# A four-layer graph network on one core: first edges by lanes, edge rows in two parts, columns in PSUM

## The chip, the cores and the metric

The kernel runs on one core of a Trainium2 chip. The metric is the device time of one execution in microseconds (us). The core has five engines that run side by side and meet through semaphores: TensorE (PE, matrix products, with its weight loads shown as PEld), VectorE (DVE), ScalarE (ACT), GpSimd (POOL, which here mostly writes the descriptors of indirect DMAs) and SyncE (SP, which issues plain DMAs).

## The reference

A graph of N = 3125 nodes with 128 features and E = 100000 edges, sorted by their destination, goes through four layers. Each has an edge stage, which reduces messages over the edges of a destination, and a node stage of dense maps. Cut to the edge stages:

```python
# layer 0: a weighted sum over edge_row = src, edge_col = dst
agg = segment_sum(edge_weight[:, None] * x[dst], src)
# layer 1: for each of 4 relations, 4 heads: softmax attention over the edges of that relation
e = leaky_relu(e_src[src] + e_dst[dst]); e_max = max(segment_max(e), 0)
e_exp = where(mask, exp(e - e_max[dst]), 0); out += segment_sum(e_exp / (sum + 1e-8) * h[src])
# layer 2: 8 heads of 16, softmax attention with self loops
w = sum(q[dst] * k[src], per head); agg = segment_sum(softmax(w) * v[src], dst)
# layer 3: the maximum over the messages of a destination
msgs = z[dst] @ Wd + z[src] @ Ws + edge_weight * ww + bm
agg = segment_max(msgs, dst)
```

## The kernel before, in words

The edges are laid out in 128 lanes (partitions) of T = 784 consecutive edges, so that a lane walks along its edges in order and a running sum, maximum or softmax is started afresh (`keep` 0, `reset` large) at each first edge of a node. What a lane leaves open at its end is merged afterwards (`carry_sums`, line 1467 on). A turn is 28 edges of every lane (BODY), 28 turns in all; a half is 14 edges of every lane (HALF), 56 in all. In each stage the engines run loops of their own, written out by hand; their order is fixed in the code and their meeting points are counts of semaphores. Every stage ends with all engines waiting for one another.

`setup_phase` loads the inputs, clears tables in HBM (28 DMAs of 1792 KB write zeros into `seg_rows`, issued from ACT's queue) and finds the first edge of each node: DVE writes one-hots of the low and high parts of all destinations (lines 433 and 435, 56 times each), PE multiplies them to a histogram (line 379), and after a prefix sum POOL scatters the node rows to their first edges (line 290, 25 indirect DMAs).

`layer0_edges` takes 28 edges of every lane per turn. Of these, 8 columns go by a one-hot over all nodes (line 669, on DVE, 3125 wide, in bf16) and 24 matmuls each into a sum that stays in PSUM (line 744); the others are grouped, summed with matmuls (line 755) and added into four tables by POOL (line 622, 20 indirect DMAs per turn).

`layer1_edges` first makes the destination scores of all edges with scans (line 1377), an addition and a maximum (lines 1380 and 1382). Then, for each half, POOL gathers 14 rows of features per lane (line 1285), ACT sets the relations of a row apart (line 1331), DVE weighs the features (line 1418: `by_head` times `weight`, both in SBUF) and carries the sums along (line 1439, 14 times 512 wide).

`layer2_edges` does the same for layer 2: POOL gathers 14 rows of keys and values (line 1862). DVE carries the query of a destination along the lane with one STT per edge (line 1924; STT is `scalar_tensor_tensor`), multiplies queries and keys (line 1933), reduces over a head (1935), finds maxima and exponentials, multiplies the values (1949) and carries the sums (1961, once per edge). The 1924 steps of a later half stand between the 1961 steps of the present one.

`layer3_edges` gathers 23 of the 28 source rows of a turn by POOL (line 2345) and makes the other 5 (FOUND) on PE: DVE writes 25 one-hots per turn (line 2421), PE multiplies them with the node table in three bf16 parts (line 2391, 150 matmuls per turn, all written out in the loop's body), ACT takes the sum out of PSUM (line 2378, the evict: one per turn), PE transposes it back (line 2397). DVE adds the weighted term (2439) and takes the running maximum (2449), once per edge each. POOL's gathers wait until DVE has used the rows before them.

## Time and profile before

| | us |
|---|---|
| runs | 5534.87, 5536.9, 5552.14 (median 5536.9) |
| the profiled execution | 5543.6 |
| its span, first to last instruction | 5541.9 |
| DVE busy | 3820.9 |
| POOL busy | 3728.7 |
| PE busy | 2066.8 |
| ACT busy | 1630.7 |

No engine is busy for the whole span, and the shares say little by themselves: each of the stages has another engine that its loop waits for. The stages can be told apart by the lines at work in them, and a table of windows over the trace shows each engine's share stage by stage. In the trace, an indirect DMA on POOL is the time in which POOL writes its descriptors, not the time of the transfer.

### The profile page before, as it was taken

How to read it: one execution, taken by the hardware profiler on the slowest of the kernel's cores; microseconds unless marked ns; L12 is line 12 of the kernel's file. 1: busy time of each engine (PE TensorE's matmuls, PEld its weight loads, DVE VectorE, ACT ScalarE, POOL GpSimd, SP SyncE). 2: the span in 40 equal slices, each digit the busy share in tenths (PEclk: the TensorE clock that was granted, in tenths of full speed). 3: DMA queues.
4: the chain of work that ended last, by engine and by line, in shares of the span. 5: the costliest groups of instructions: out<-in, count | busy, mean ns of one | idle time of the engine just before them, and what ended most of it. 6: DMA issues, size and time to landing. Idle time of an engine off the chain costs nothing. (4 is left out here: it accounts for less than half of the span.)

```text
span 5541.9 us, 60851 instructions
## 1 busy us (share of the span) xinstructions
PE 2066.8 (37%) x11608; PEld 1135.7 (20%) x11801; DVE 3820.9 (69%) x9079; ACT 1630.7 (29%) x5124; POOL 3728.7 (67%) x2964
## 2 busy tenths in 40 slices
PE   2699999997600000000030000000004366666665
PEld 1354444443300000000020000000002233333333
DVE  9676666664588788888875666666666566666666
ACT  0333333332338787787720000000002100000000
POOL 0688888887177777777447888888871455555553
PEclk9899999998855555555555555555556687888887
DMA  9555555555336666666635555555542222222222
GB/s 405 149 108 93 101 95 97 101 96 102 103 112 253 234 234 225 244 224 234 249 97 171 168 168 175 175 168 169 176 157 65 77 89 88 87 90 86 89 84 67
DMA packets 282650, 818.58 MB, mean 148 GB/s; under 512 B 62837, under 2 KB 178053, under 8 KB 270386
## 3 DMA queue, kind: packets, MB, share of 16 engines
q1 hardware_dynamic: 99250, 505.87, 25.0%
q0 software_dynamic: 170640, 250.33, 20.6%
q10 hardware_dynamic: 12528, 60.37, 2.7%
q14 instruction: 219, 1.79, 0.1%
q8 instruction: 13, 0.21, 0.0%
HBM read 367.85 MB, written 448.51 MB: 147 GB/s over the span
## 5 line engine op out<-in xcount | busy, mean ns | idle before, releaser
L1862 POOL DMA_INDIRECT arena<-table,arena x784 | 993.2, 1267 | 238.8 <-issue 238.8
L622 POOL DMA_INDIRECT tab<-arena x560 | 990.2, 1768 | 189.1 <-issue 147.0
L2345 POOL DMA_INDIRECT arena<-table,arena x649 | 628.1, 968 | 489.9 <-DVE arena L2439 304.2
L1512 PE MATMUL psum<-ident,arena 128*128 128x128 f32 x15 | 3.7, 428 | 2529.7 <-DVEq L1540 2529.7
L744 PE MATMUL psum<-arena 128*128 128x512 bf16 (+1 forms) x4592 | 927.1, 356 | 6.4 <-issue 0.4
L1285 POOL DMA_INDIRECT arena<-table,arena x588 | 711.2, 1210 | 189.6 <-issue 177.0
L2391 PE MATMUL psum<-arena 128*128 128x128 bf16 (+1 forms) x3969 | 659.5, 324 | 220.6 <-issue 157.5
L1331 ACT ACTIVATE arena<-arena 128x128 f32<-128x128 f32 x1974 | 599.2, 388 | 180.2 <-DVE arena L1439 140.4
L1439 DVE SCALAR_TENSOR_TENSOR arena<-arena 128x512 f32<-128x512 f32 x728 | 544.9, 749 | 13.4 <-issue 1.2
L744 PEld LDWEIGHTS psum<-arena 128*128 128x128 bf16 x4704 | 434.2, 99 | 475.0 <-issue 27.3
L1512 PEld LDWEIGHTS psum<-ident,arena 128*128 128x128 f32 x15 | 2.7, 214 | 2530.3 <-DVEq L1540 2530.0
L2391 PEld LDWEIGHTS psum<-arena 128*128 128x128 bf16 x4050 | 350.1, 106 | 521.4 <-issue 270.5
L1933 DVE TENSOR_TENSOR arena<-arena 128x1792 f32<-128x1792 f32 x56 | 113.4, 2025 | 354.5 <-DMA arena<-table,arena 250.5
L2378 ACT ACTIVATE arena<-psum 128x640 f32<-128x640 f32 x27 | 19.0, 703 | 1047.8 <-DMA arena<-table 979.6
L2449 DVE SCALAR_TENSOR_TENSOR arena<-arena 128x128 f32<-128x128 f32 x784 | 278.2, 355 | 37.1 <-DVE arena L2449 5.6
L779 ACT ACTIVATE arena<-psum 128x387 f32<-128x387 f32 x224 | 98.8, 441 | 696.4 <-POOLq L621 558.6
L680 DVE SCALAR_TENSOR_TENSOR arena<-arena 128x128 f32<-128x128 f32 x784 | 278.8, 356 | 25.4 <-issue 3.6
L1961 DVE SCALAR_TENSOR_TENSOR arena<-arena 128x136 f32<-128x136 f32 x784 | 274.2, 350 | 17.0 <-DVE arena L1954 15.6
L1924 DVE SCALAR_TENSOR_TENSOR arena<-arena 128x128 f32<-128x128 f32 x784 | 269.7, 344 | 16.5 <-issue 8.6
L2421 DVE TENSOR_SCALAR arena<-arena 128x640 bf16<-128x640 f16 x675 | 279.5, 414 | 0.4 <-DMA arena<-table 0.4
L647 DVE SCALAR_TENSOR_TENSOR arena<-arena 128x3 f32<-128x3 f32 x224 | 49.5, 221 | 325.7 <-ACT arena L779 325.7
L2439 DVE SCALAR_TENSOR_TENSOR arena<-edge_w,arena,psum 128x128 f32<-128x128 f32 x135 | 45.9, 343 | 325.3 <-PE psum L2397 325.3
(404 smaller groups left out, 4530.1 us busy)
## 6 DMA issues: line engine op xcount, KB each, us to landing
rows<-arena SPq DMA_DIRECT2D x56, 3808.0 KB
arena<-seg_rows SPq DMA_DIRECT2D x112, 896.0 KB
rows<-arena SPq DMA_DIRECT2D x56, 1008.0 KB
seg_rows<-arena ACTq DMA_DIRECT2D x28, 1792.0 KB
rows<-arena SPq DMA_DIRECT2D x56, 896.0 KB
arena<-table,arena POOLq DMA_INDIRECT x2021
arena<-src_lanes SPq DMA_DIRECT2D x56, 448.0 KB
tab<-arena POOLq DMA_INDIRECT x560
```

Source lines behind the costliest of these rows:

```text
L622: eng.indirect_dma_start(out=m.tabs[j], out_offset=bass.IndirectOffsetOnAxis(ap=idx[g][:, k:k + 1], axis=0), in_=rows[g][:, k, 0:D], in_of ...
L680: eng.scalar_tensor_tensor(out=xr[h][:, j, :], in0=prev, scalar=keeps[:, s:s + 1], in1=xr[h][:, j, :], op0=ALU.mult, op1=ALU.add).then_inc ...
L744: t = eng.matmul(ps[:, c, 0:w], part[n // 2 % PAIRS][:, n % 2, :], hot[n % HOTS][:, lo:lo + w], start=False, stop=False, skip_group_check= ...
L1285: eng.indirect_dma_start(out=feat[k][:, j, :], out_offset=None, in_=m.table1, in_offset=bass.IndirectOffsetOnAxis(ap=idx[k][:, j:j + 1], a ...
L1331: eng.activation(apart[:, t, r * D:(r + 1) * D], feat[k][:, t, 0:D], ACT.Copy, scale=hot[k % 2][:, t, r:r + 1]).then_inc(masked, 1)
L1439: v.put(eng.scalar_tensor_tensor(out=row[:, j, 0:SUM], in0=row[:, j - 1, 0:SUM] if j else old, scalar=keeps[h][:, j:j + 1], in1=apart[:, j ...
L1862: eng.indirect_dma_start(out=kv[k][:, j, :], out_offset=None, in_=m.table2, in_offset=bass.IndirectOffsetOnAxis(ap=idx[k][:, j:j + 1], axi ...
L1961: v.put(eng.scalar_tensor_tensor(out=row[:, j, 0:MAX], in0=row[:, j - 1, 0:MAX] if j else old, scalar=keeps[h][:, j:j + 1], in1=row[:, j, ...
L2345: eng.indirect_dma_start(out=feat[h][:, j, :], out_offset=None, in_=m.table3, in_offset=bass.IndirectOffsetOnAxis(ap=idx[h][:, j:j + 1], a ...
L2391: t = eng.matmul(found[:, c:c + w], part[:, b, :], hot[b][:, c:c + w], start=(b == 0 and p == 0), stop=(b == NB - 1 and p == 2))
L2421: eng.tensor_scalar(hot[b], keys, block_ids[:, b:b + 1], None, ALU.is_equal).then_inc(hot_made, 1)
L2449: eng.scalar_tensor_tensor(out=rows[h][:, j, :], in0=rows[h][:, j - 1, :] if j else rows[1 - h][:, HALF - 1, :], scalar=resets[:, s:s + 1] ...
```

## The change

Preparation. The histogram is gone. PE spreads the first destination of every lane to all lanes, DVE counts for each node how many lanes begin below it, which names the lane in which the node's edges begin; POOL gathers that lane's row of 784 destinations (25 indirect DMAs, from a copy in HBM), and DVE counts in each row the destinations below the node. Only the first 10 of 28 parts of `seg_rows` are cleared in the preparation; the other 36 halves are cleared by SP in turns 0 to 3 of `layer0_edges`, and node rows that belong there are scattered by POOL between its turns 3 and 4.

Layer 0: three of eight one-hots per turn go from DVE to ACT, each in two passes (`Abs` of the distance, then `Relu` of one minus it).

Layer 1: exponentials, weights and 6 of 14 columns of the set-apart features lie in PSUM; the last three edges of a half are weighed by three DVE products of 512 elements instead of ACT copies and the wide product; scores are prepared in quarters, with two maxima (`tensor_tensor`) in place of one reduction.

Layer 2: the queries of a half lie in PSUM, filled by ACT, and one scan of 1920 elements carries them in place of 14 STTs; the product with the values has its exponentials in PSUM.

Layer 3: 6 of 28 rows are found by PE and 22 gathered. PE's 25 blocks are no longer written out in the loop's body but run as one block, an inner loop of seven passes of three blocks, and three more. ACT makes the weighted term in PSUM, DVE adds the gathered rows to a whole half at once and takes the maxima with one scan of 1920 elements; ACT spreads the resets and turns the scanned states back.

Node stages: some additions and subtractions move from DVE to PE and ACT.

```diff
-FOUND = 5
+FOUND = 6
+TOGETHER = 3
+BY_SCALAR = (0, 2, 4)
...
+                for b in range(NB):
+                    if b % BY == 0:
+                        eng.wait_ge(rows_in[b // BY], 16 * BY)
+                    step(eng.tensor_scalar(lane_rows[:, b, :], lane_rows[:, b, :], node_c[:, b:b + 1], None, ALU.is_lt))
+                    last = step(eng.tensor_reduce(within[:, b:b + 1], lane_rows[:, b, :], AX.X, ALU.add))
...
+                with eng.Fori(0, CLEARING) as i:
+                    turn(i)
+                eng.wait_ge(rows_cleared, 16 * 2 * (TURNS - ZEROED))
+                for b in range(NB):
+                    eng.indirect_dma_start(out=m.seg_rows, out_offset=bass.IndirectOffsetOnAxis(ap=m.late_start[:, b:b + 1], axis=0),
+                                           in_=m.xN[:, b, :], in_offset=None).then_inc(late_put, 16)
...
+                def one_hot(i, n):
+                    eng.activation(hot[n % HOTS], m.node_ids, ACT.Abs, bias=marks[:, CENTRED, s:s + 1], scale=-1.0).then_inc(apart, 1)
+                    eng.activation(hot[n % HOTS], hot[n % HOTS], ACT.Relu, bias=m.ones[:, 0:1], scale=-1.0).then_inc(hot_by_scalar, 1)
...
-        ex = [A(RH, COLS) for _ in range(2)]
+        ex = [m.psum[:, h, 0:RH * COLS].rearrange("p (a t) -> p a t", t=COLS) for h in range(2)]
-        weight = A(HALF, H1)
+        weight = [m.psum[:, h, RH * COLS:RH * COLS + APART * H1].rearrange("p (t a) -> p t a", a=H1) for h in range(2)]
...
+                    if step == 0:
+                        ins = eng.tensor_tensor_scan(query, all_keeps[k % 2].rearrange("p f t -> p (f t)"), query, 0.0, ALU.mult, ALU.add)
+                    elif step == 1:
+                        ins = eng.tensor_tensor(prod, by_edge[:, 1:COLS, :], kv[k][:, :, 0:D], ALU.mult)
...
-                    for b in range(NB):
-                        eng.wait_ge(hot_made, i * NB - NB + b + 1)
-                        for p, part in enumerate(parts):
-                            for c, w in CHOPS:
-                                t = eng.matmul(found[:, c:c + w], part[:, b, :], hot[b][:, c:c + w], start=(b == 0 and p == 0),
+                    block_sums(0, 0, first=True)
+                    with eng.Fori(0, (NB - 1) // TOGETHER - 1) as g:
+                        hold(eng, hot_made, i * NB - NB + g * TOGETHER + TOGETHER + 1)
+                        for n in range(TOGETHER):
+                            block_sums(g, 1 + n)
...
+                    eng.tensor_tensor(by_edge[:, 1:n + 1, :], feat[h][:, 0:n, :], by_edge[:, 1:n + 1, :], ALU.add).then_inc(summed, 1)
+                    eng.tensor_tensor_scan(maxima[h].rearrange("p f t -> p (f t)"), resets[h].rearrange("p f t -> p (f t)"),
+                                           msg, -BIG, ALU.add, ALU.max).then_inc(scanned, 1)
```

On DVE in `layer2_edges`, a piece of a half's steps before (1961 carries the sums of this half, 1924 the queries of a later one):

```order
L1933 TENSOR_TENSOR arena<-arena 128x1792
L1158 REGISTER_ALU
L1961 SCALAR_TENSOR_TENSOR arena<-arena 128x136
L1923 REGISTER_ALU
L1924 SCALAR_TENSOR_TENSOR arena<-arena 128x128
L1929 REGISTER_ALU
L1935 TENSOR_REDUCE arena<-arena 128x14x8
```

and the same place of the change (2053 is the scan of the queries, 2056 the product, 2058 the reduction, 2086 the sums):

```order
L2052 REGISTER_ALU
L2053 SCALAR_TENSOR_TENSOR psum<-arena,psum 128x1920
L2086 SCALAR_TENSOR_TENSOR arena<-arena 128x136
L2056 TENSOR_TENSOR arena<-psum,arena 128x1792
L2086 SCALAR_TENSOR_TENSOR arena<-arena 128x136
L2058 TENSOR_REDUCE arena<-arena 128x14x8
```

The small query steps are gone, one scan stands ahead of the product, and the product takes one of its inputs from PSUM.

On ACT in `layer3_edges`, the whole body of the loop over turns before (2370 copies indices for POOL, 2378 is the evict):

```order
L2374 ISA
L2370 ISA
L2370 ACTIVATE arena<-src 128x14
L2376 ISA
L2378 ACTIVATE arena<-psum 128x640
L2370 ISA
L2370 ACTIVATE arena<-src 128x14
```

and of the change (2513 makes the weighted terms, 2526 turns states back, 2519 spreads resets, 2544 is the evict, 2503 copies indices):

```order
L2513 ACTIVATE psum<-edge_w,arena 128x128 x14
...
L2526 ACTIVATE arena<-arena 128x1792
...
L2519 ACTIVATE arena<-reset 128x128x14
L2542 ISA
L2544 ACTIVATE arena<-psum 128x768
L2503 ISA
L2503 ACTIVATE arena<-src 128x14
L2507 REGISTER_ALU
L2513 ACTIVATE psum<-edge_w,arena 128x128 x8
```

The copy of the indices for the first 14 gathers of a turn now stands behind the evict, where it stood ahead of it.

## Rows read from the trace of the kernel before

**Rows 1.** Windows by stage: us; busy (instructions) of PE, PEld, DVE, ACT, POOL; clock; DMA.
```profile
0.00:194.00 194.00, 43.76 (x844) 35.88 (x844) 153.87 (x161) 10.70 (x17) 36.82 (x48) 0.94 0.86 339
194.00:1384.00 1190.00, 1070.80 (x5726) 565.36 (x5838) 762.56 (x2049) 423.23 (x1260) 993.41 (x565) 0.96 0.56 101
...
1524.50:2774.00 1249.50, 0.00 (x0) 0.00 (x0) 1034.95 (x1557) 922.22 (x3091) 937.58 (x785) 0.50 0.60 223
2774.00:2919.50 145.50, 46.04 (x199) 39.85 (x199) 107.08 (x342) 34.70 (x60) 59.05 (x52) 0.57 0.32 97
2919.50:4171.60 1252.10, 0.00 (x0) 0.00 (x0) 826.85 (x2077) 101.61 (x414) 994.15 (x785) 0.50 0.51 169
...
4329.00:5469.00 1140.00, 694.68 (x4104) 374.38 (x4185) 732.31 (x2305) 32.15 (x89) 628.25 (x650) 0.79 0.27 87
```

**Rows 2.** Groups by line, 0 to 194 us: busy, mean ns, idle before and releaser.
```profile
L433 DVE TENSOR_TENSOR arena<-arena 128x1792 bf16<-128x1792 bf16 x56 | 112.9, 2016 | 0.4 <-DVE arena L428 0.4
...
L435 DVE TENSOR_TENSOR arena<-arena 128x350 bf16<-128x350 bf16 x56 | 28.7, 512 | 0.0
L290 POOL DMA_INDIRECT seg_rows<-xN,start x25 | 28.2, 1127 | 148.0 <-DVE arena L463 140.7 <-issue 7.3
...
L471 DVE TENSOR_REDUCE arena<-arena 128x1 f32<-128x784 f32 x1 | 1.0, 969 | 0.0
```

**Rows 3.** Groups by line, 194 to 1384 us (layer 0's edges).
```profile
L622 POOL DMA_INDIRECT tab<-arena x560 | 990.2, 1768 | 189.1 <-issue 147.0 <-DMA tab<-arena 24.9 <-ACT arena L779 11.1
...
L669 DVE TENSOR_SCALAR arena<-arena 128x3125 bf16<-128x3125 f16 x224 | 234.0, 1045 | 0.0
```

**Rows 4.** Groups by line, 1524.5 to 2774 us (layer 1's edges).
```profile
L1285 POOL DMA_INDIRECT arena<-table,arena x588 | 711.2, 1210 | 189.6 <-issue 177.0 <-ACT arena L1331 11.1 <-DVEq L1365 1.4
...
L1433 DVE TENSOR_TENSOR_SCAN arena<-arena 128x240 f32<-128x240 f32 x56 | 36.8, 658 | 1.9
...
L1377 DVE TENSOR_TENSOR_SCAN arena<-keep,arena 128x392 f32<-128x392 f32 x32 | 29.8, 1013 | 8.8 <-DMA arena<-seg_dst 8.7
...
L1382 DVE TENSOR_REDUCE arena<-arena 128x3136 f32<-128x12544 f32 x1 | 22.4, 22361 | 0.0
```

**Rows 5.** Timeline of layer 2's edges: start, duration, engine, line.
```profile
3513.32 0.95 POOL L1862 DMA_INDIRECT arena<-table,arena  x1 [0.30 <-issue]
...
3513.82 2.02 DVE L1933 TENSOR_TENSOR arena<-arena 128x1792 f32<-128x1792 f32 x1 [6.85 <-issue]
3514.57 2.09 POOL L1862 DMA_INDIRECT arena<-table,arena  x1 [0.30 <-issue]
```

**Rows 6.** Groups by line, 2919.6 to 4171.6 us (layer 2's edges).
```profile
L1862 POOL DMA_INDIRECT arena<-table,arena x784 | 993.2, 1267 | 238.8 <-issue 238.8
L1961 DVE SCALAR_TENSOR_TENSOR arena<-arena 128x136 f32<-128x136 f32 x784 | 274.2, 350 | 17.0 <-DVE arena L1954 15.6 <-DVE arena L1961 0.4 <-issue 0.3
```

**Rows 7.** Groups by line, 4329 to 5469 us (layer 3's edges).
```profile
L2391 PE MATMUL psum<-arena 128*128 128x128 bf16 (+1 forms) x3969 | 659.5, 324 | 220.6 <-issue 157.5 <-DVE arena L2421 59.1
L2345 POOL DMA_INDIRECT arena<-table,arena x649 | 628.1, 968 | 489.9 <-DVE arena L2439 304.2 <-issue 184.8 <-ACT arena L2359 0.8
...
L2378 ACT ACTIVATE arena<-psum 128x640 f32<-128x640 f32 x27 | 19.0, 703 | 1047.8 <-DMA arena<-table 979.6 <-PE psum L2391 68.3
```

**Rows 8.** Timeline of ACT in layer 3's edges: its last two evicts.
```profile
5430.46 0.70 ACT L2378 ACTIVATE arena<-psum 128x640 f32<-128x640 f32 x1 [39.12 <-DMA arena<-table]
...
5460.38 0.70 ACT L2378 ACTIVATE arena<-psum 128x640 f32<-128x640 f32 x1 [28.99 <-PE psum L2391]
```

**Rows 9.** Timeline of PE in layer 3's edges, 5385 to 5432 us.
```profile
5392.78 11.57 PE L2391 MATMUL psum<-arena 128*128 128x128 bf16 x76 [0.22 <-issue]
...
5420.27 0.22 PE L2391 MATMUL psum<-arena 128*128 128x128 bf16 x1 [0.34 <-issue]
```

**Rows 10.** Timeline of POOL in layer 3's edges: first and last of 14 gathers.
```profile
5410.22 0.94 POOL L2345 DMA_INDIRECT arena<-table,arena  x1 [3.21 <-DVE arena L2439]
...
5426.80 0.94 POOL L2345 DMA_INDIRECT arena<-table,arena  x1 [0.30 <-issue]
```

More of the change, by code:

```diff
@@ L43 @@
 SRC, CENTRED, TO_SPARE = range(3)
-FOUND = 5
+FOUND = 6
 BATCH = FOUND * P
+TOGETHER = 3
+assert (NB - 1) % TOGETHER == 0
+BY_SCALAR = (0, 2, 4)
+BY_VECTOR = tuple(n for n in range(PLACED) if n not in BY_SCALAR)
+assert all(n < PLACED - HOT_LAG for n in BY_SCALAR)
 assert PLACED % HOTS == 0 and GROUPS % DEEP == 0 and POOLED % TABS == 0 and sum(SIZES) + PER_HALF == HALF and N == 2 * HALF_N + 1
@@ L375, in _ @@
-                with eng.Fori(0, TURNS) as i:
-                    for h in range(2):
-                        eng.wait_ge(hot_made[h], 2 * i + 2)
-                        for j in range(HALF):
-                            t = eng.matmul(ps[:, 7, 0:NB], hot_lo[h][:, j, :], hot_hi[h][:, j, :], start=False, stop=False,
-                                           skip_group_check=True)
-                        t.then_inc(hot_free[h], 1)
-                eng.matmul(ps[:, 7, 0:NB], nul, nul[:, 0:NB], start=False, stop=True).then_inc(deg_done, 1)
@@ L1201, in layer1_edges @@
         ed = A(T, H1)
-        apart = A(HALF, REL * D)
+        apart_sb = A(HALF - IN_PSUM, REL * D)
+        apart = [apart_sb[:, t, :] if t < HALF - IN_PSUM else m.psum[:, 8 - HALF + t, :] for t in range(HALF)]
         feat = [A(HALF, HS) for _ in range(RING - 1)]
@@ L2378, in _, with block_sums @@
                     eng.activation(turned_rows, found, ACT.Copy).then_inc(evicted, 1)
-                    stage(i, 1, i * (HALF - FOUND) + HALF)
+                    next_indices(i, 0, i * HALF + HALF)
+                    scale(i, 1, HALF - FOUND)
+                    turn_back(i, 0)
+                    spread_resets(i + 1, 0)
+                    next_indices(i, 1, i * (HALF - FOUND) + HALF)
+                turn_back(TURNS - 1, 1)
             @block.tensor
             def _(eng):
-                eng.wait_ge(low_made, 2)
+                def block_sums(g, n, first=False, last=False):
+                    for p, part in enumerate(part_cols):
+                        for c, w in CHOPS:
+                            t = eng.matmul(found[:, c:c + w], part[:, bass.ds(g * (TOGETHER * D) + n * D, D)],
+                                           hot_cols[:, bass.ds(g * (TOGETHER * BATCH) + n * BATCH + c, w)],
+                                           start=(first and p == 0), stop=(last and n == TOGETHER and p == 2))
+                    t.then_inc(hot_used, 1)
@@ L2402, in _ @@
                 f = Steps(eng, begun)
-                f.then(eng.memset(rows[1][:, HALF - 1, :], -BIG))
-                eng.engine_nop().then_inc(weighed, 1)
+                for h in range(2):
+                    f.put(eng.memset(resets[h], -BIG))
+                f.then(eng.memset(maxima[1], -BIG))
+                eng.engine_nop().then_inc(found_summed, 1)
                 eng.engine_nop().then_inc(scanned, 1)
+                eng.engine_nop().then_inc(summed, 1)
                 eng.wait_ge(scanned, 1)
@@ L2443, in half @@
[L2443 to L2450 removed]
+                    eng.wait_ge(scaled, 2 * i + h + 1)
@@ L2452, in _ @@
+                    for hot_of in hots[1:]:
+                        one_hot(*hot_of)
                 EARLY = HALF - 1
-                stage(0)
-                half(0, 0, HALF, HALF, [])
+                eng.wait_ge(ids_made, 1)
+                half(0, 0, HALF, HALF, [(1, b) for b in range(EARLY)])
                 split()
-                eng.wait_ge(ids_made, 1)
-                half(0, 1, HALF, HALF, [(1, b) for b in range(EARLY)])
+                half(0, 1, HALF, HALF, [(1, b) for b in range(EARLY, NB)])
@@ L2464, in _ @@
-                half(last, 0, HALF, last * HALF + HALF, [(last, b) for b in range(EARLY, NB)])
+                half(last, 0, HALF, last * HALF + HALF, [])
                 half(last, 1, HALF - FOUND, last * (HALF - FOUND) + HALF, [])
-                eng.wait_ge(scanned, TURNS * BODY + 1)
-                f.then(eng.tensor_copy(m.lane_end[:, 0:D], rows[1][:, HALF - 1, :]))
+                eng.wait_ge(scanned, 2 * TURNS + 1)
+                f.then(eng.tensor_copy(m.lane_end[:, 0:D], maxima[1][:, :, HALF]))
```

705 lines of the change are left out of this document (413 added, 292 removed).

## The prediction

> **What bounds the kernel now.** I read the windows by stage first, since the shares over the whole span mix stages with different limits. They show six stretches [rows 1]: a preparation of 194 us with DVE busy for 154, four edge stages of 1190, 1250, 1252 and 1140 us, and node stages between them. In layers 0, 1 and 2 POOL is the engine to look at: 993, 938 and 994 us busy. Then the groups by line, stage by stage. POOL's indirect DMAs have idle time ahead of them that is almost all "issue" [rows 3, 4, 6]: nothing else holds them up, so POOL with its gaps fills the stage (layer 2: 993.2 + 238.8 = 1232 of 1252). In layer 3 that is not so: POOL waits 304 us for DVE, PE has its own idle time, and no engine is busy for more than 732 of 1140 us [rows 1, 7]. Here the timelines tell what ends last.
>
> **Why POOL is slow in layers 1 and 2.** In the timeline a gather takes 0.95 us with DVE idle; the next but one, which starts during a wide product of DVE (2.02 us, both inputs in SBUF), takes 2.09 [rows 5]. The mean is 1.267 us in layer 2 and 937.58 / 785 = 1.194 in layer 1 [rows 1, 6]. So POOL loses 784 x (1.267 - 0.95) = 249 us in layer 2 and 784 x (1.194 - 0.95) = 191 us in layer 1 to what DVE does beside it. That is all that could be won there by POOL alone.
>
> The Trainium skill, SBUF — State Buffer, § Who interferes with whom, has it that a DVE instruction with at most one SBUF input, outside the two-port modes, does not contend with GpSimd; that is the rule by which the columns in PSUM would help. The same section infers that a `tensor_tensor`, which takes only the read side of the shared ports, does not hold up descriptor generation, and by that the wide products were never the cause. The trace is against the second: 2.09 beside the product, 0.95 without [rows 5].
>
> **Preparation.** Gone: 112.9 + 28.7 = 141.6 us of one-hots on DVE, for which POOL's first scatter waits (140.7) [rows 2]. New on the same path: a comparison and a reduction over 25 x 128 = 3200 elements, at 0.969 us per 784 each 3.96, so 8; 25 gathers of 1.13 us with DVE's counting behind them, 25 pairs of passes over 784 elements at 0.97 or less each, so at most 48.5 and at least 28 (POOL alone); about 5 for the first landing. Together 62 at most. POOL's 25 scatters stay (28.2 + 7.3). Saved: 141.6 - 62 = 80 us, between 50 (hand-overs between the 50 counting steps) and 105. The clearing shrinks from 51 to 18 MB, which at the stage's 339 GB/s is 54 us and lies beside it [rows 1].
>
> **Layer 0.** POOL pays 25 more scatters between two turns, 35.5 us as in the preparation. DVE loses 3 x 28 = 84 one-hots of 1.045 us [rows 3]; if each held POOL for its whole length that is 88 us back, if none 0; I take half, 44. ACT gets 168 passes of 3125 elements; the evict of 640 takes 0.703 us [rows 7], so 3.4 each and 577 us more, on 423: 1000 of 1190, which fits but leaves little. PE has 1071 of 1190 and caps any gain. SP's clearing of 33 MB in four turns is put beside a DMA share of 0.56, and may cost 10. Sum 0, from -50 to +60.
>
> **Layer 1.** The product's weights, the exponentials and 6 of 14 columns go to PSUM, the other 8 carried sums stay with two SBUF inputs. I take 0.6 of the 191 us, 115; bounds 0 and 191. DVE's 1035 us [rows 1] lose little and stand close behind, which is why I don't take more. Preparation of the scores: two maxima over 6272 and 3136 elements at 2.02 per 1792 are 10.6 in place of 22.4; 64 scans of 196 in place of 32 of 392: the two rows give (1013 - 658) / 152 = 2.34 ns per element [rows 4], so 0.555 each, 35.5 in place of 29.8. Net 6. Together -120 (-6 to -195).
>
> **Layer 2.** 784 carried queries go; they are like the sums that remain (0.35 us each, about 270 us) [rows 6]. In their place 56 scans of 1920: 1.013 + 1528 x 0.00234 = 4.6 us, 257 together, so DVE's 827 us hardly move, but POOL has two wide products with one PSUM input and no small steps beside it. 0.6 of 249 is 150; bounds 0 and 249. ACT has 102 of 1252 us and takes two copies of 1792 per half, about 4 us, unseen.
>
> **Node stages.** Additions move from DVE (107 of 145.5 us in the one after layer 1 [rows 1]) to PE and ACT: -20, from 0 to -30.
>
> **Layer 3.** An evict ends a turn. Its idle time ahead is 39.12 us, so the turn is 40 [rows 8], and in 979.6 of the 1047.8 us the releaser is the landing of a gather, not PE [rows 7]. That is odd, since the evict waits only for PE's sums. The timelines: 14 gathers run from 5410.22 to 5427.74, PE's last matmul shown stands at 5420.27, the evict at 5430.46 [rows 8 to 10]. In the last turn no such run of gathers follows, and the evict is released by PE after 29.9 us (5460.38 - 5430.46) [rows 8]. So PE's end is only told, or only reached, when the run of gathers is over; "issue" idle of 157.5 us ahead of PE's matmuls is of the same kind [rows 7].
>
> In the change the indices for the next gathers stand behind the evict on ACT, so each turn has 22 gathers in one run that begins with the evict: 0.7 + 0.2 + 22 x (0.95 + 0.30) + 2.7 (5430.46 - 5427.74) = 31.1 us. PE's own work is 659.5 / 27 = 24.4 per turn, times 768 / 640 is 29.3 at the clock of these rows (0.79), plus transposes and the evict, 31.5. DVE's work falls: 28 maxima of 0.355 and 22 of the additions become two scans (9.2) and two wide additions. So 31 to 31.5, 26 periods of 40 - 31.3 = 8.7 less, 226; some 6 go for ACT's longer start. -220, from 0 to -290 (PE at full clock and untroubled, 28.8).
>
> The Trainium skill, Runtime: NRT & Kernel Launch, § Instruction fetch mechanics, says that a taken branch out of the window of fetched pages forces a fetch before execution goes on. By that PE's written-out loop of 150 matmuls would be what stops it, the inner loop cures it, and the turn would be about 29 us; but the same section gives PE a window of 2048 instructions, into which the old body fits, and the stop ends with the gathers. I don't use it for the sum.
>
> **Sum.** -80 + 0 - 120 - 150 - 20 - 220 = -590. From the profiled execution's 5543.6 that is 4954; the median of the runs is 6.7 lower, so 4947, rounded to 4945.
>
> **Rivals.** (B) PE suffers more. If gathers hold PE up, one run of 27.5 us without the gap between two runs starves it longer. PE does 9 or 10 us of work under a run before it slows (76 matmuls in 11.57 us, then gaps [rows 9]); the remaining two thirds of 29.3, some 19, then follow the run, and a turn is 27.5 + 19 = 46 us: layer 3 at +26 x 6 = +156 in place of -220, 5320. For it: the rows 8 and 9; against: the body of PE's loop is short now, should that be the cause. (C) PSUM doesn't free POOL, because its descriptors meet DVE's output and not its second input: layers 1 and 2 keep only 6 us, 4945 + 114 + 150 = 5210. For it: the inference of the skill above; against: rows 5. (D) Slower: scans over PSUM are dear. Layer 2's half is 22.4 us of which DVE has 827 / 56 - 4.8 = 10 beside the scan; layer 3's turn has about 17.5 beside two. At 12.4 us per scan layer 2 gains nothing and layer 3 is at 42; each further us costs 56 + 54 = 110. The gains of the other stages, 220 less 60, are used up at 14 us, three times the 4.6 that SBUF scans extrapolate to. At 16 it is 5543.6 - 160 + 110 x 3.6 = 5780. Nothing in the trace shows a scan on PSUM, for or against.
>
> **How the numbers follow.** Forecast 0.55 (own range 4790 to 5110), B 0.20, C 0.18, D 0.03, 0.04 for mixtures of gains smaller still. Range 4780 to 5300: it holds the forecast, C and about half of B. Faster by over 0.3% (about what a measurement of this kernel tells from no change) 0.95, within 0.01, slower 0.04.
>
> **What would show it.** Preparation: layer 0's first instruction near 114 us. Layer 1 and 2: POOL's mean near 1.05 us, and gathers of 0.95 beside the wide products; if these still stretch, C. Layer 3: evicts 31 us apart and 22 gathers without a wait between them; 29 or less would mean that PE was never held up by gathers as such, 44 or more is B. Scans of 1920 elements near 4.6 us. Layer 0: stage within 60 us of 1190, ACT busy near 1000. The forecast fails as a whole if any two edge stages keep their time.

## The result: 5.9% slower, and the profile after

The changed kernel takes 5866.5 us (median of 8 runs, 5861.4 to 5872.9) against 5537.8 us of the kernel before (8 runs, 5532.9 to 5552.1): a ratio of 1.059, 95% interval 1.0578 to 1.0602. I had forecast 4945 us and given slower a chance of 0.04. The profiled execution took 5849.2 us, with a span of 5847.5.

The windows by stage of the changed kernel (us; busy time and instructions of PE, PEld, DVE, ACT and POOL; granted clock; DMA share; GB/s), the answer to [rows 1]. They are the preparation, the edges of layers 0 and 1, the nodes behind layer 1, and the edges of layers 2 and 3:

```profile
0.00:132.70 132.70, 11.35 (x60) 9.34 (x60) 63.83 (x104) 10.51 (x18) 61.17 (x72) 0.84 0.76 287
132.70:1355.60 1222.90, 1076.55 (x5726) 567.67 (x5838) 669.43 (x1965) 917.32 (x1428) 973.12 (x590) 0.95 0.60 127
...
1495.60:2900.60 1405.00, 0.00 (x0) 0.00 (x0) 1022.34 (x1645) 913.76 (x2979) 808.49 (x785) 0.50 0.54 198
2900.60:3043.00 142.40, 62.99 (x255) 39.73 (x255) 86.73 (x303) 41.35 (x82) 60.02 (x52) 0.70 0.33 99
3043.20:4233.80 1190.60, 0.00 (x0) 0.00 (x0) 888.94 (x1352) 286.00 (x525) 751.61 (x785) 0.50 0.53 178
...
4382.60:5778.50 1395.90, 803.90 (x4185) 430.49 (x4212) 624.67 (x1013) 492.31 (x852) 597.82 (x623) 0.76 0.22 71
```

Against [rows 1] the preparation is 61 us shorter and layer 2's edges 62 us; layer 0's edges are 33 us longer, layer 1's 155, layer 3's 251 (taken to the last instruction of the stage; its window in [rows 1] ends 4 or 5 us ahead of it). In layer 1 no engine is busy longer than before, and POOL is busy 129 us less (808 for 938). In layer 3 ACT has taken work over (492 us for 32) and PE is busy 109 us longer, but every engine is free for 592 of 1396 us or more. The time went into waiting.

**POOL was freed, as planned.** The timeline of layer 2's edges in the changed kernel (start, duration, engine, line), the answer to [rows 5]:

```profile
3500.33 0.95 POOL L1976 DMA_INDIRECT arena<-table,arena  x1 [0.30 <-issue]
3501.59 0.94 POOL L1976 DMA_INDIRECT arena<-table,arena  x1 [0.30 <-issue]
...
3499.84 2.02 DVE L2073 TENSOR_TENSOR arena<-arena,psum 128x1792 f32<-128x1792 f32 x1 [0.31 <-issue]
...
3503.64 4.16 DVE L2053 TENSOR_TENSOR_SCAN psum<-arena,psum 128x1920 f32<-128x1920 f32 x1
```

Beside the wide product, which still takes 2.02 us but reads one input from PSUM, a gather takes 0.95 us, where it took 2.09 [rows 5]. The groups by line of the two stages (busy, mean ns, idle before and its releasers), the answer to [rows 4] and [rows 6], with the list of what POOL's gathers of layer 1 (line 1359) sat idle for:

```profile
L1359 POOL DMA_INDIRECT arena<-table,arena x588 | 613.1, 1043 | 362.9 <-issue 181.5 <-ACT arena L1407 127.5 <-DVE psum L1501 41.1
L1359 POOL DMA_INDIRECT xT<-table,arena x196 | 194.4, 992 | 148.9 <-ACT arena L1407 62.2 <-issue 57.3 <-DVE psum L1501 21.7
  ACT arena L1407: 189.7, 17
  DVE psum L1501: 62.8, 7
L1976 POOL DMA_INDIRECT arena<-table,arena x784 | 750.6, 957 | 380.9 <-issue 234.8 <-DVEq L2079 142.6 <-DVEq L2037 3.6
```

The mean of a gather fell from 1.210 to 1.043 us in layer 1 and from 1.267 to 0.957 in layer 2, there within 0.01 us of the 0.95 of a lone gather. But POOL, whose idle time before was nearly all "issue" (time in which an engine waits for nothing that the profile shows; only 13 us in layer 1 were for others), now waits 253 us for ACT and DVE in layer 1 and 146 us for DVE in layer 2: the buffers that it would fill come free late.

**Layer 3: the turn is 50 us.** The groups, the answer to [rows 7] (the first three of the page, the last from the groups by line of the stage):

```profile
L2476 POOL DMA_INDIRECT arena<-table,arena x622 | 597.7, 961 | 758.7 <-ACT arena L2503 571.0
L2558 PE MATMUL psum<-arena 128*128 (+2 forms) x4023 | 780.4, 350 | 551.9 <-issue 508.8
L2544 ACT ACTIVATE arena<-psum 128x768 f32<-128x768 f32 x27 | 21.9, 811 | 796.3 <-PE psum L2558 796.3
...
L2630 DVE TENSOR_TENSOR_SCAN arena<-arena,psum 128x1920 f32<-128x1920 f32 x56 | 231.9, 4141 | 0.3 <-DVE psum L2620 0.2
```

PE's matmuls have 509 us of "issue" idle before them (157.5 before [rows 7]), and POOL waits 571 us for ACT's copy of the indices, which stands behind the evict. The timelines of ACT, POOL and PE through one turn, the answer to [rows 8 to 10]:

```profile
5314.24 0.81 ACT L2544 ACTIVATE arena<-psum 128x768 f32<-128x768 f32 x1 [28.88 <-PE psum L2558]
...
5325.39 4.16 ACT L2513 ACTIVATE psum<-edge_w,arena 128x128 f32<-128x128 f32 x14
...
5364.23 0.81 ACT L2544 ACTIVATE arena<-psum 128x768 f32<-128x768 f32 x1 [29.94 <-PE psum L2558]
...
5315.90 0.95 POOL L2476 DMA_INDIRECT arena<-table,arena  x1 [21.50 <-ACT arena L2503]
...
5343.82 1.04 POOL L2476 DMA_INDIRECT arena<-table,arena  x1 [0.30 <-issue]
...
5316.11 8.72 PE L2558 MATMUL psum<-arena 128*128 128x256 bf16 x53
5325.32 0.38 PE L2558 MATMUL psum<-arena 128*128 x1 [0.49 <-issue]
...
5344.28 0.37 PE L2558 MATMUL psum<-arena 128*128 x1 [2.22 <-issue]
5347.13 17.07 PE L2558 MATMUL psum<-arena 128*128 x88 [2.47 <-issue]
```

Between 5325 and 5345 the trace shows one matmul every 2.8 us or so, each with "issue" ahead of it: PE waits for no semaphore. POOL's 22 gathers end at 5344.86, and from 5347.13 the remaining 88 matmuls run without a stop. The windows of PE over the gathers and behind them say the same (us, busy, clock, DMA share, GB/s):

```profile
5315.90:5344.90 29.00, 12.39 (x63) 0.72 0.37 118
5344.90:5364.30 19.40, 17.07 (x88) 0.81 0.01 3
```

So 63 matmuls in 29 us under the gathers, 88 in 19.4 behind them. PE's end is not only told late: the work itself is done late. ACT is not held up in the same way here: while PE stands, 14 of its instructions (line 2513) run from 5325.39 to 5329.55, one per 0.30 us.

**Layer 1 has the same steps on ACT.** The timeline of ACT in layer 1's edges; POOL's run of 28 gathers, one per 1.25 us or a little more, begins at 2001.20 and ends at 2037.65:

```profile
2006.36 3.60 ACT L1407 ACTIVATE arena<-arena 128x128 f32<-128x128 f32 x12
...
2033.31 0.39 ACT L1368 ACTIVATE arena<-reset 128x224 f32 x1 [1.19 <-issue]
2034.71 0.40 ACT L1407 ACTIVATE arena<-xT,arena 128x128 f32<-128x128 f32 x1 [1.01 <-issue]
2036.11 0.40 ACT L1407 ACTIVATE arena<-xT,arena 128x128 f32<-128x128 f32 x1 [1.00 <-issue]
...
2041.03 1.86 ACT L1407 ACTIVATE arena<-xT,arena 128x128 f32<-128x128 f32 x6 [0.31 <-issue]
2042.80 3.56 ACT L1407 ACTIVATE psum<-xT,arena 128x128 f32<-128x128 f32 x12
```

Early in the run twelve copies take 3.60 us, 0.30 each. Late in it they start 1.40 us apart, twice 0.70; from 3.4 us after it, 0.30 again. The next run of gathers then has to wait for the buffers (10.28 us at 2047.93).

The kernel before has no such steps here. These are the largest groups of ACT's copies in layer 1, from the pages of the kernel before, of the changed kernel and of experiment 1:

```profile
L1331 ACT ACTIVATE arena<-arena 128x128 f32<-128x128 f32 x1974 | 599.2, 388 | 180.2 <-DVE arena L1439 140.4
...
L1407 ACT ACTIVATE arena<-arena 128x128 f32<-128x128 f32 x1344 | 428.2, 390 | 187.1 <-issue 152.4
...
L1409 ACT ACTIVATE arena<-arena 128x128 f32<-128x128 f32 x1344 | 411.1, 387 | 337.4 <-DVE arena L1528 306.5
```

Before, the copies waited mostly for DVE; in the changed kernel mostly for nothing that the profile shows; where POOL's runs are broken, for DVE again.

### The profile page after: what moved, and what is told of

Its sections match the earlier page's. It is cut to its first block and busy times, and to the rows that moved or that the text cites. A ratio compares the mean times of both kernels' runs of the same rounds, so it can differ in the third digit from the quotient of the medians.

```text
span 5847.5 us, 58561 instructions
## 1 busy us (share of the span) xinstructions
PE 2173.3 (37%) x11050; PEld 1179.1 (20%) x11189; DVE 3548.2 (61%) x6949; ACT 2770.7 (47%) x6085; POOL 3332.9 (57%) x2986
## 3 DMA queue, kind: packets, MB, share of 16 engines
q0 software_dynamic: 172176, 255.22, 19.6%
## 5 line engine op out<-in xcount | busy, mean ns | idle before, releaser
L2476 POOL DMA_INDIRECT arena<-table,arena x622 | 597.7, 961 | 758.7 <-ACT arena L2503 571.0
L2558 PE MATMUL psum<-arena 128*128 (+2 forms) x4023 | 780.4, 350 | 551.9 <-issue 508.8
L1976 POOL DMA_INDIRECT arena<-table,arena x784 | 750.6, 957 | 380.9 <-issue 234.8
L1359 POOL DMA_INDIRECT arena<-table,arena x588 | 613.1, 1043 | 362.9 <-issue 181.5
L2558 PEld LDWEIGHTS psum<-arena 128*128 (+1 forms) x4050 | 414.1, 102 | 915.0 <-issue 686.8
L801 PEld LDWEIGHTS psum<-arena 128*128 128x128 bf16 x4704 | 435.1, 99 | 476.9 <-issue 30.2
L1526 DVE SCALAR_TENSOR_TENSOR arena<-arena,psum 128x512 f32<-128x512 f32 x336 | 250.7, 746 | 179.4 <-remote 73.7
L1526 DVE SCALAR_TENSOR_TENSOR arena<-arena 128x512 f32<-128x512 f32 x392 | 290.6, 741 | 103.3 <-ACT arena L1407 61.1
L2606 DVE TENSOR_SCALAR arena<-arena 128x768 bf16<-128x768 f16 x675 | 244.3, 419 | 115.2 <-DMA arena<-table 58.3
L732 DVE SCALAR_TENSOR_TENSOR arena<-arena 128x128 f32<-128x128 f32 x784 | 275.7, 352 | 25.4 <-DVE arena L766 5.0
L1359 POOL DMA_INDIRECT xT<-table,arena x196 | 194.4, 992 | 148.9 <-ACT arena L1407 62.2
L850 ACT ACTIVATE arena<-arena,ones 128x3125 bf16<-128x3125 bf16 x84 | 243.8, 2902 | 2.7
```

The costliest lines, as they stand in the source:

```text
L732: eng.scalar_tensor_tensor(out=xr[h][:, j, :], in0=prev, scalar=keeps[:, s:s + 1], in1=xr[h][:, j, :], op0=ALU.mult, op1=ALU.add).then_inc ...
L801: t = eng.matmul(ps[:, c, 0:w], part[n // 2 % PAIRS][:, n % 2, :], hot[n % HOTS][:, lo:lo + w], start=False, stop=False, skip_group_check= ...
L850: eng.activation(hot[n % HOTS], hot[n % HOTS], ACT.Relu, bias=m.ones[:, 0:1], scale=-1.0).then_inc(hot_by_scalar, 1)
L1359: eng.indirect_dma_start(out=feat[k][:, j, :], out_offset=None, in_=m.table1, in_offset=bass.IndirectOffsetOnAxis(ap=idx[k][:, j:j + 1], a ...
L1526: v.put(eng.scalar_tensor_tensor(out=row[:, j, 0:SUM], in0=row[:, j - 1, 0:SUM] if j else old, scalar=keeps[h][:, j:j + 1], in1=apart[j], ...
L1976: eng.indirect_dma_start(out=kv[k][:, j, :], out_offset=None, in_=m.table2, in_offset=bass.IndirectOffsetOnAxis(ap=idx[k][:, j:j + 1], axi ...
```

## The experiments

All edits are to the changed kernel, but for the one named so. The main theory: a run of gathers that nothing interrupts lets the other engines go on only in steps, after the first 9 us or more of it; what DVE did to POOL before kept breaking these runs. In the expectations the theories have letters: with G it is the gathers until they have landed, with Q the unbroken queue of them, so that a pause is enough, with F PE's instruction fetch, with W the change's own new steps, with P the pitch alone (the time from one gather's start to the next). Where no interval is given it is one execution each, read by stages, each from its first instruction to the first of the next. So taken, the edges of layers 1, 2 and 3 have 1250, 1268 and 1145 us in the kernel before and 1406, 1203 and 1396 in the changed one. Where an edit does not touch them, layer 1 came out between 1387 and 1432 and layer 2 between 1182 and 1210, so that less than 30 us there says nothing.

**1. Runs of seven.** In layers 1, 2 and 3 POOL waits after 7 gathers until they have landed, and then issues the next 7.

```diff
                             ... .then_inc(landed[k], 16)
+                            if j % 7 == 6 and j < HALF - 1:
+                                hold(eng, landed[k], 16 * HALF * i + 16 * j + 16)
```

> The changed kernel; in layers 1, 2 and 3 POOL waits after each run of 7 gathers until these have landed (about 2 us per 7, so a mean pitch of about 1.55 us in place of 1.25). Theory G (a long unbroken run of gathers holds up what the other engines report, and that ends when the gathers in flight have landed): the issue gaps of 0.7 us and its multiples on ACT, DVE and PE go; layer 1's stage falls from 1405 to about 1270, layer 3's turn from 50 to 35-38 us, total 5300 to 5450. Theory W (the new steps on PSUM and the inner loop of PE are themselves slow): no gain, POOL's added 110 us per stage show, total 5870 to 6100.

5486.3 us, with the kernel before at 5536.5 on the same chip. Layer 3 went from 1396 to 1094 us and layer 2 from 1203 to 1156, layer 1 only from 1406 to 1380, which is not to be told from no gain: ACT's steps are gone there (its row above), but POOL spent 181 + 98 us waiting for the landings themselves. POOL waits more and the kernel is 6% faster, so the unbroken runs cost more than the waits that break them; that the new steps themselves are slow (W) does not fit.

**2. A pause after each gather.** One memset of 224 columns (0.30 us) on POOL behind each gather: in layer 3's timeline the pitch goes from 1.25 to about 1.42 us, and nothing waits for a DMA.

```diff
+                            hold(eng, padded, RING * HALF * i + k * HALF + j + 1)
+                            eng.memset(m.pad[:, :], 0.0).then_inc(padded, 1)
```

> The changed kernel; in layers 1, 2 and 3 POOL clears 224 columns of a spare tile after each gather (about 0.3 us more per gather, the same mean pitch as waiting after each 7, but never a moment with nothing in flight). Theory G with landing as what ends it: the gaps stay, total above 5850. Theory P (only the pitch counts: at 1.5 us and more per gather the others keep up): as good as waiting after each 7, 5300 to 5450. Theory W: 5870 to 6100.

5616.5 us: layer 1 at 1291, layer 2 at 1178, layer 3 at 1294. The steps did not go, they became shorter: in PE's timeline a matmul or two now come every 0.7 or 1.4 us, where one came every 2.8. A thinner stream holds less, and is still a stream. The total lies between the two forecasts, above 5850 for G and at most 5450 for P.

**3. PE's loop written out** as it was before (25 blocks in the loop's body).

```diff
-                    with eng.Fori(0, (NB - 1) // TOGETHER - 1) as g:
-                        hold(eng, hot_made, i * NB - NB + g * TOGETHER + TOGETHER + 1)
-                        for n in range(TOGETHER):
-                            block_sums(g, 1 + n)
...
+                    for b in range(NB):
+                        eng.wait_ge(hot_made, i * NB - NB + b + 1)
```

> The changed kernel with PE's blocks of layer 3 written out in the body of the loop over turns, as before the change (150 matmuls, a wait per block), in place of the inner loop. Theory G: PE's loop body doesn't matter, 5850 to 5890. Theory F (PE stops because its long body is fetched again): the inner loop was a gain, so 100 us or more slower, 5970 and up.

5849.4 us, layer 3 at 1359 against 1396: a little shorter, where the theory had the whole kernel 100 us or more slower. Nor are there fetches to blame: from 4450 to 5300 us the changed kernel's instruction queues moved one packet in all. The fetch theory falls. The Trainium skill, Runtime: NRT & Kernel Launch, § Instruction fetch mechanics, gives PE an instruction memory of 2048 instructions, into which both bodies fit; that agrees.

**4. Indices ahead.** ACT copies the indices of the next turn's first gathers ahead of its wait for PE.

```diff
                     spread_resets(i, 1)
+                    next_indices(i, 0, i * HALF + HALF)
                     eng.wait_ge(hot_used, i * NB + NB)
...
-                    next_indices(i, 0, i * HALF + HALF)
```

> The changed kernel; in layer 3 ACT copies the indices of the next 14 gathers ahead of the evict, as before the change, so that a turn's 22 gathers are not one run that begins with the evict. Theory G: the turn falls from 50 to about 42-45 us, total 5660 to 5760. If only the count of gathers per turn mattered: no difference, 5850 to 5890.

5698.5 us: layer 3 at 1213. POOL's gathers now start while PE finishes the turn before, so the run that PE suffers from is not laid in full behind its start. The place of that one copy was worth 183 us, about two fifths of what this stage lost against the forecast.

**5. Three edits at once:** the indices ahead; layer 1's weights back in SBUF; waits for the landing after each 7 gathers in layer 2 (the last of a half too) and in layer 3 after 7.

```diff
-        weight = [m.psum[:, h, RH * COLS:RH * COLS + APART * H1].rearrange("p (t a) -> p t a", a=H1) for h in range(2)]
+        weight = [A(APART, H1) for _ in range(2)]
```

> The changed kernel with: layer 1's weights back in SBUF (the wide product again has two SBUF inputs and holds POOL for 2 us per half); layer 2 waits after each 7 gathers until they have landed; layer 3 copies indices ahead of the evict and waits after each 7 gathers. Theory G: layer 1's stage 1405 -> 1260-1300 although POOL's gathers get longer; layer 2 about 1155 or less; layer 3's turn 34-36 us, stage about 1010; total 5270 to 5350. If the port only costs POOL time and nothing else: layer 1 slower than 1405 by some 40 us.

5585.4 us, with the kernel before at 5531.2; I had expected 5270 to 5350. The groups by line (the page):

```profile
L1976 POOL DMA_INDIRECT arena<-table,arena x784 | 751.7, 959 | 605.8 <-DMA arena<-table,arena 348.6
L1359 POOL DMA_INDIRECT arena<-table,arena x588 | 637.5, 1084 | 315.1 <-issue 179.9
```

Layer 3 fell to 1003 us. Layer 2 rose to 1394: at the end of a half there is nothing for POOL to do but wait, and the landings cost 349 us. In layer 1 the edit undoes a part of the relief, and POOL's gathers do get longer (1.084 us for 1.043); the stage got shorter all the same, 1332 for 1406, in this one execution 55 us under the spread given above. This is the change's logic turned round: hindering POOL a little is a gain.

**6. Layer 3 without its gathers** (left out, POOL only raises their semaphores).

```diff
-                        eng.indirect_dma_start(out=feat[h][:, j, :], out_offset=None, in_=m.table3,
-                                               in_offset=bass.IndirectOffsetOnAxis(ap=idx[h][:, j:j + 1], axis=0)).then_inc(landed[h], 16)
+                        eng.nop().then_inc(landed[h], 16)
```

> The changed kernel; layer 3 leaves its 22 gathers per turn out (POOL only counts the semaphores on), all else stays. Theory G: no gaps on PE, ACT and DVE, turn 28-30 us (PE at full clock), stage about 880, total about 5330. Theory W: turn still above 40 us.

5225.2 us, layer 3 at 758. Its window (columns as above), the group of PE's matmuls, and two evicts in ACT's timeline:

```profile
4395.00:5153.00 758.00, 682.09 (x4185) 413.24 (x4212) 612.41 (x1013) 494.17 (x852) 0.15 (x1) 0.97 0.20 77
...
L2557 PE MATMUL psum<-arena 128*128 x3402 | 558.4, 326 | 0.0
...
5003.64 0.81 ACT L2543 ACTIVATE arena<-psum 128x768 f32<-128x768 f32 x1 [6.10 <-PE psum L2557]
5029.87 0.81 ACT L2543 ACTIVATE arena<-psum 128x768 f32<-128x768 f32 x1 [6.10 <-PE psum L2557]
```

The turn is 26.2 us, and PE's "issue" idle is gone. All other work of the stage is there, so the gathers cost 638 of its 1396 us, though POOL's 598 us of them were meant to lie beside PE's work. The granted clock is 0.97 here and 0.76 with them; PE's busy time falls from 804 to 682 us, which is 122 of the 638.

**7. and 8. Half the bytes, half the lanes.** Each of layer 3's gathers moves half of each row; then each moves whole rows for 64 of the 128 lanes (the other half is left out in both).

```diff
-                        eng.indirect_dma_start(out=feat[h][:, j, :], out_offset=None, in_=m.table3,
+                        eng.indirect_dma_start(out=feat[h][:, j, 0:D // 2], out_offset=None, in_=m.table3.rearrange("n (a d) -> (n a) d", a=2),
...
+                        eng.indirect_dma_start(out=feat[h][0:P // 2, j, :], out_offset=None, in_=m.table3,
+                                               in_offset=bass.IndirectOffsetOnAxis(ap=idx[h][0:P // 2, j:j + 1], axis=0)).then_inc(landed[h], 16)
```

> The changed kernel; layer 3 gathers 64 of the 128 columns of a row (half the bytes, as many descriptors; the other half of each row is left out). If the number of gathers and their descriptors in flight hold the others up: turn still 48-50 us. If the bytes or the time of the transfers do: turn below 42.

> The changed kernel; layer 3 gathers the rows of 64 of the 128 lanes (half the descriptors and half the bytes; the other lanes are left out). If descriptors count: the gaps begin later or not at all, turn below 42 us. If only POOL's instructions count: 48-50 us.

5850.7 and 5858.0 us, with layer 3 at 1396 and 1390: no difference. With half the lanes a gather is issued in 0.938 us in place of 0.961. So neither the bytes nor the number of rows fetched makes the steps, and DMA bandwidth is not the cause. The number of DMA packets was not varied: the pages count 172176 on the gathers' queue in the changed kernel and in both of these, 152272 without layer 3's gathers, so 32 per gather each time.

**9. and 10. Pauses that wait for no DMA.** After each 7 gathers POOL does 3, then 6 memsets of 224 columns, each waiting for the one before (in layer 3's timeline 1.15 and 2.6 us from the end of one gather to the start of the next, in place of 0.30); the indices ahead as in 4.

```diff
+                            if j % 7 == 6:
+                                eng.wait_ge(padded, 3)
+                                eng.sem_clear(padded)
+                                eng.memset(m.pad[:, :], 0.0).then_inc(padded, 1)
+                                eng.wait_ge(padded, 1)
...
```

> The changed kernel, layer 3's indices copied ahead of the evict; in layers 1, 2 and 3 POOL makes a pause after each 7 gathers that doesn't wait for any DMA: 3 memsets of a spare tile one after the other, about 1.4 us. Theory Q (the others' reports pass whenever POOL writes no descriptors, whatever is still in flight): half as good as a pause of 2.8 us, layer 1 near 1250, layer 2 near 1170, layer 3's turn 36-38 us, total 5300 to 5450. Theory G (only the landing of what is in flight lets them pass): as without pauses, layers 1 and 2 at 1405 and 1203, total about 5650.

> The same with 6 memsets per pause, about 2.8 us, as long as waiting for the landing took in layer 3. Theory Q: gaps gone in layers 2 and 3, turn of layer 3 33-36 us, total 5250 to 5350. Theory G: as without pauses but POOL 2 x 2.8 us longer per half, total 5650 or more.

5439.9 us with 3 (the kernel before beside it: 5552.0): layers 1, 2 and 3 at 1251, 1159 and 1181. 5499.3 us with 6: 1384, 1269 and 999. Of the two the short pause is better in layers 1 and 2, the long one in layer 3; with 6 the total misses the 5250 to 5350 of Q. POOL waits for no landing, so the gain needs no such wait. Whether the rows must have landed before the others go on is not separated by this: by the packet times of the trace the last rows of a run land some 1.2 to 1.45 us after its last gather, which is about when the short pause ends. Where the pauses are long POOL itself fills the stage again, as the windows of layer 2 with 6 memsets show:

```profile
3021.80:4290.30 1268.50, 1.80 (x6) 1.00 (x6) 889.88 (x1374) 291.27 (x527) 945.56 (x1459) 0.50 0.50 167
```

POOL's 946 us with its 234 of "issue" gaps make 1180 of 1269.

**11. The kernel before, with a wait for the landing after 7 of each 14 gathers in layer 3.**

```diff
+                        if j == 6 and not isinstance(i, int):
+                            hold(eng, landed[h], 16 * (HALF if h == 0 else HALF - FOUND) * i + (16 * FOUND if h else 0) + 16 * j + 16)
```

> The kernel before, with one edit in layer 3: after 7 gathers of a run POOL waits until they have landed (twice per turn). If the dense runs were what delayed the evict there too: turn of 40 falls to 34-36 us, total 5400 to 5440. If POOL's chain of gathers itself set the turn: it grows by 2-4 us per turn, total 5590 to 5640.

5454.6 against 5552.0 us: layer 3 at 1068 in place of 1145. The evicts in ACT's timeline, the answer to [rows 8]:

```profile
5036.02 0.70 ACT L2380 ACTIVATE arena<-psum 128x640 f32<-128x640 f32 x1 [30.68 <-PE psum L2393]
5073.34 0.70 ACT L2380 ACTIVATE arena<-psum 128x640 f32<-128x640 f32 x1 [30.65 <-PE psum L2393]
```

A turn is 37.3 us, where it was 40, so the runs of 14 held PE up in the kernel before already. The gain is smaller than I expected; the wait also delays POOL (78 us of landings).

**12. Layer 3 with memsets in place of the gathers** (3 for each; the gathers are left out), so that POOL is about as busy as before and writes no descriptors.

```diff
-                        eng.indirect_dma_start(out=feat[h][:, j, :], out_offset=None, in_=m.table3,
...
+                        eng.memset(m.pad[:, :], 0.0).then_inc(padded, 1)
+                        eng.nop().then_inc(landed[h], 16)
```

> The changed kernel; layer 3's 22 gathers per turn are left out and POOL makes 3 memsets of a spare tile in place of each (about 0.95 us of work and a pitch near the gathers'). Theory Q as stated (only the writing of descriptors holds the others up, not POOL being busy): as without gathers, turn 26-28 us, layer 3 750-780 us, total 5220 to 5250. If any dense run of POOL instructions does it: turn above 40.

5187.8 us, layer 3 at 763, with POOL busy for 572 us of it (598 with the gathers). A busy POOL as such holds nobody up; the gathers do.

**13. and 14. What the experiments point to.** The indices ahead; 3 memsets after 7 gathers in layers 1 and 2 and 6 in layer 3, then 2 and 5.

```diff
+                eng.nop().then_inc(padded, 2)
...
+                            if j % 7 == 6:
+                                eng.wait_ge(padded, 2)
+                                eng.sem_clear(padded)
+                                eng.memset(m.pad[:, :], 0.0).then_inc(padded, 1)
+                                eng.wait_ge(padded, 1)
+                                eng.memset(m.pad[:, :], 0.0).then_inc(padded, 1)
```

> The changed kernel with pauses of 3 memsets after each 7 gathers in layers 1 and 2, of 6 in layer 3, and layer 3's indices copied ahead of the evict. By the stages of the earlier runs (1251, 1159, 999 us) 5250 us; theory Q: 5230 to 5280, 5% faster than before. If the stages did not add up: above 5350.

> The same with 2 memsets in layers 1 and 2 and 5 in layer 3. Theory Q: POOL's own time per half falls by 0.9 us (-50 us per layer) but more of the gaps stay: between 5200 and 5330; the side tells which of the two counts for more.

The first takes 5266.7 us (5 runs), a ratio of 0.9527 to the kernel before (0.9506 to 0.9549; 5522.9 us in 9 runs). The second takes 5240.4 us (4 runs), 0.9467 (0.9440 to 0.9495): 5.3% faster than the kernel before and about 11% faster than the change without pauses. Its windows of the edges of layers 1, 2 and 3:

```profile
1502.40:2742.90 1240.50, 0.00 (x0) 0.00 (x0) 1018.56 (x1645) 900.84 (x2979) 879.35 (x1009) 0.50 0.61 224
2884.50:4068.30 1183.80, 1.81 (x6) 1.01 (x6) 891.54 (x1374) 286.66 (x527) 817.51 (x1011) 0.50 0.54 179
4207.10:5180.00 972.90, 755.71 (x4212) 428.88 (x4212) 650.28 (x1013) 496.21 (x852) 740.07 (x1048) 0.91 0.32 102
```

POOL does more in each of them than in the changed kernel, and the stages are 165, 19 and 423 us shorter (the 19 alone say nothing). Against the kernel before, the gain lies in the preparation (59), layer 2 (84) and layer 3 (172); layer 1 (9) hardly gains, and layer 0 loses 37.

## Why the prediction was wrong, point by point

**The sum.** The forecast was wrong in sign because of layers 1 and 3, and both for one reason. I had seen in layer 3 of the kernel before that PE's end comes only when a run of gathers is over, and priced it as rival B with 0.20 for that stage alone. In layers 1 and 2 I took POOL's lost time as a pure loss, which freeing it would give back. By the rows of ACT's copies above and by layer 1 in experiment 5, DVE's hold on POOL also kept the gathers from holding up the others, and that cover I did not name. Whether it did so by breaking the runs or by stretching their pitch (in layer 1 a mean of 1.210 us and a gap of 0.30, now 1.043 and 0.30) no run separates.

**Layer 3, -220 predicted, +251 measured.** The failing step is "so 31 to 31.5", where the longest of two chains side by side was taken: 22 gathers, and PE's 29.3 us. They don't run side by side. PE does some 9 us of work before it slows and most of the rest behind the run, and that is rival B's sum: it gave 19 us behind the run and a turn of 46. Measured are 19.4 us (5344.86 to 5364.23) and a turn of 49.99; the difference is 1.66 us from evict to first gather, which B left out, and a run of 28.96 us in place of 27.5. Its condition held, its price for the stage (+156) was 95 us too low, and its total of 5320 much more so, since it left the other stages their gains. The edit that laid the whole run behind the evict, the copy of the indices, I had seen in the order and read as harmless ("one run that begins with the evict"); it cost 183 us (4). One row was also misread: the `arena<-table` that [rows 7] name ahead of the evict is not a gather, which they call `arena<-table,arena`, and in the code the evict waits for two counts that PE alone raises. The row shows that PE's count came late, not that a landing was waited for.

**Layer 1, -120 predicted, +155 measured.** The term itself came out: POOL's busy time fell by 129 us where I took 115. The failing step is that the stage would follow it. POOL's new waits, 189.7 us for ACT's copies and 62.8 for DVE's additions with 16 more for ACT, take 255 us more than before, and the end behind its last gather is 22 us longer. ACT and DVE are busy 914 and 1022 us of 1405; they are not the bound by their work, but by the steps in which they get it done. With pauses (9) the same work takes 1251 us. Even so the 120 us did not come: the best of the stage is 1240 (14), 9 us under the kernel before, with DVE busy for 1019 of it and POOL, pauses included, for 879 besides its gaps. What bounds it there is not shown.

**Layer 2, -150 predicted, -62 measured.** POOL's busy time fell by 243 of the 249 us that the bound allowed: the relief was larger than I took. 146 us of it came back as POOL's waits for DVE, and some 39 ahead of its first and behind its last gather. DVE is busy 889 us, not the 827 of before. The failing step is the same as in layer 1, that the stage would follow POOL, though the sign was right; with pauses (9) the stage takes 1159 us, 109 less than before. The scans over PSUM take 4.16 us, where I had extrapolated 4.6 from SBUF; rival D, which needed 12 or more, falls by that row.

**Rival C** (PSUM does not free POOL) falls by the timeline: 0.95 beside a wide product, and none of layer 2's 784 gathers takes more than 1.085. The Trainium skill, SBUF — State Buffer, § Who interferes with whom, has it that a DVE instruction with at most one SBUF input, outside the two-port modes, does not contend with GpSimd, and the trace agrees, 0.957 us of mean in layer 2. What the same section infers of `tensor_tensor`, that descriptor generation does not suffer from it, the two traces are against: 1.267 us of mean with both inputs in SBUF.

**The preparation, -80 predicted, -61 measured,** inside its bounds. The groups by line of that stretch, the answer to [rows 2]:

```profile
L306 POOL DMA_INDIRECT seg_rows<-xN,arena x25 | 27.5, 1099 | 44.9 <-DVE end L485 37.6 <-issue 7.3
...
L465 DVE TENSOR_SCALAR arena<-arena 128x784 f16<-128x784 f16 x25 | 13.7, 548 | 25.2 <-DMA arena<-dst_rows,arena 24.4
```

The counting waits 24.4 us for its rows to land, for which I had 5. Its passes were cheaper than the 48.5 allowed (13.7 us for the comparisons and 24.2 for the sums), so about half of the difference of 19 lies elsewhere.

**Layer 0, 0 predicted, +33 measured,** inside its bounds, from rows of this stage that answer to [rows 3]:

```profile
L661 POOL DMA_INDIRECT tab<-arena x560 | 944.8, 1687 | 233.8 <-issue 150.1 <-DMA tab<-arena 58.8 <-ACT arena L836 14.9
L669 POOL DMA_INDIRECT seg_rows<-xN,late_start x25 | 25.1, 1003 | 7.6 <-issue 7.6
...
L850 ACT ACTIVATE arena<-arena,ones 128x3125 bf16<-128x3125 bf16 x84 | 243.8, 2902 | 2.7
```

POOL's gain is 45 us for 44 taken, the 25 late scatters cost 33 for 35.5. What I did not have is 34 us more of waits for the table's landings (58.8 for 24.9). An ACT pass takes 2.90 us where I took 3.4, and ACT is busy for 917 where I had 1000.

**The nodes** behind layer 1 take 142 us for 145.5, where DVE's work there fell by 20: it was not what they waited for.

## What to carry to other kernels

An engine that slows another down may be pacing it: before a contention is removed, look at what the faster engine's work does to the rest, above all where a stage shows "issue" idle that ends when some run of DMA issues ends. Where POOL issues indirect DMAs back to back, break them into runs (seven is the one length tried here) by a pause of its own that waits for no DMA, size it by stage, and count the pauses against POOL's time. When a sign of such a hold is seen in one stage, price it in every stage that the change moves towards it.

## What the runs showed of the hardware

- After 9 us (layer 3, PE) to some 20 us (layer 1, ACT) of gathers at a pitch of 1.25 us, instructions of PE and ACT start mostly at multiples of some 0.70 us: 1.40 on ACT in layer 1, 2.8 on PE in layer 3. Not every engine is held at once: ACT still runs 14 instructions at 0.30 us each in layer 3 while PE stands. They go on at their own pace some 2 to 4 us after POOL's last gather. What stands ahead of them is "issue" idle, not a semaphore.
- It is not the bytes (7), not the rows per gather (8), not POOL being busy (12), not PE's loop (3), and POOL need not wait for the landing (9, 10). Pauses of 3 memsets (1.15 us or more) for each 7 gathers bring layer 1 from 1406 to 1251 us; layer 3 was shortest with 5 memsets, 2.2 us (973), and took 999 with 6.
- The Trainium skill, SBUF — State Buffer, § Who interferes with whom, says of contention for SBUF's ports that PE and ACT never wait on anyone. The rows do show both waiting under POOL's gathers; whether a port has any part in it, no run here shows.
- By what the gathers hold the others up, and where the 0.70 us come from, stays open: the runs vary how the gathers are issued, and none looks further.
